# Four graph layers on one core: loads of the first edge stage moved ahead, receiver terms of the last stage in fp32

**Trace summary.** One profiled execution on the slowest core, in us unless ns is written; L12 is line 12 of the kernel. 1 busy time (PEld: TensorE's weight loads), 2 busy tenths in 40 slices (PEclk: granted clock), 3 DMA queues, 4 the chain that ended last, 5 costly groups with the idle time before them and its releaser, 6 DMA issues. The chain is left out here.

```text
span 1448.8 us, 22439 instructions
## 1 busy us (share of the span) xinstructions
PE 1167.5 (81%) x5132; PEld 578.5 (40%) x5132; DVE 1092.7 (75%) x2078; ACT 898.0 (62%) x1340; POOL 758.2 (52%) x796
## 2 busy tenths in 40 slices
PE   3556465999999999999997769997666777777776
PEld 2345453333333333333332447443542333333333
DVE  5799774788888888888885766233535999999997
ACT  2344456677777777777773457332656777767674
POOL 3477664688788878888875422366222221221220
PEclk9577777999999999999998979999797999999998
DMA  8311112455444444545551000000002333333332
GB/s 225 85 47 40 54 40 97 158 175 169 173 177 163 176 176 164 179 171 166 178 170 47 0 1 1 0 0 0 1 19 64 105 109 102 104 115 95 109 111 75
DMA packets 102642, 146.30 MB, mean 101 GB/s; under 512 B 18404, under 2 KB 57512, under 8 KB 102568
## 3 DMA queue, kind: packets, MB, share of 16 engines
q1 hardware_dynamic: 99592, 140.92, 30.2%
q10 hardware_dynamic: 2976, 4.59, 1.1%
HBM read 107.29 MB, written 38.17 MB: 100 GB/s over the span
## 5 line engine op out<-in xcount | busy, mean ns | idle before, releaser
L1543 PE MATMUL PS<-WORK,WT 128*128 128x512 f32 x448 | 220.9, 616 | 0.2 <-DVE WORK L952 0.2
L1725 PE MATMUL PS<-WORK 128*128 128x512 bf16 x576 | 144.0, 387 | 85.0 <-ACT PS L1389 82.8
L952 DVE SCALAR_TENSOR_TENSOR WORK<-PS,COLB,WORK 128x1024 f32<-128x1024 f32 x112 | 143.8, 1284 | 83.3 <-PE PS L1543 82.4
L1266 ACT ACTIVATE WORK<-PS,COLB 128x1024 f32<-128x1024 f32 x112 | 124.7, 1114 | 130.2 <-PE PS L1568 130.2
L687 POOL TENSOR_TENSOR WORK<-WORK 128x512 f32<-128x512 f32 x112 | 142.1, 1269 | 88.9 <-DVE WORK L952 88.9
L1125 DVE SCALAR_TENSOR_TENSOR WORK<-PS,WORK 128x1024 f32<-128x1024 f32 x112 | 136.9, 1223 | 35.0 <-PE PS L1725 23.6
L1226 ACT ACTIVATE WORK<-X,STAT 128x128 f32<-128x128 f32 (+1 forms) x256 | 105.5, 485 | 76.7 <-DVE STAT L881 75.8
L957 DVE TENSOR_TENSOR WORK<-PS,WORK 128x1024 f32<-128x1024 f32 x112 | 137.2, 1225 | 13.1 <-PE PS L1554 1.6
L1389 ACT COPY PS<-WORK 128x1024 f32<-128x1024 f32 x96 | 97.7, 1018 | 73.9 <-DVE WORK L1125 72.3
L766 POOL TENSOR_TENSOR WORK<-YR,WORK 128x1024 f32<-128x1024 bf16 (+1 forms) x16 | 34.1, 2130 | 208.7 <-ACT WORK L1399 208.7
L1554 PE MATMUL PS<-WORK 128*128 128x512 bf16 x576 | 141.5, 382 | 0.0
(11 more groups left out here) (221 smaller groups left out, 2323.2 us busy)
## 6 DMA issues: line engine op xcount, KB each, us to landing
WORK<-neighbour_squares SPq DMA_DIRECT2D x112, 512.0 KB, 3.8
one_hots<-WORK SPq DMA_DIRECT2D x112, 256.0 KB, 2.9
WORK<-one_hots SPq DMA_DIRECT2D x112, 256.0 KB, 2.6
WORK<-adj_dram SPq DMA_DIRECT2D x32, 256.0 KB, 3.0
WORK<-neighbour_parts SPq DMA_DIRECT2D x448, 3.0 KB
out_dram<-X SPq DMA_DIRECT2D x16, 256.0 KB, 2.8
late_maps<-WORK SPq DMA_DIRECT2D x16, 192.0 KB
WORK<-late_maps SPq DMA_DIRECT2D x32, 64.0 KB, 1.9
```

Source lines behind the costliest of these rows:

```text
L952: nc.vector.scalar_tensor_tensor(M[w], bank(3, 2), b2c, GS, ALU.add, ALU.mult).then_inc(s_l1["prod"], 1)
L1266: nc.scalar.activation(SP[w], bank(1, 2).rearrange("p (g e) -> p g e", g=2), ACT.Exp, bias=b1c)\
L1543: last = mm(bank(3 + g), WT[:, W2, :], SP[w][:, g, :], start=True, stop=True)
L1725: last = mm(bank(2 * u + g), g4(PARTS[v][:, w, 1, :], (q // 3) * 2 + g), OHB[u][:, g * GC:(g + 1) * GC], start=False, stop=True, skip_grou ...
```

**Old kernel.**

- median of 3 runs: 1450.93 us (1447.52 to 1451.13)
- profiled execution, its own time: 1450.57 us
- its span: 1448.8 us
- busy share of PE, DVE, ACT, POOL: 81%, 75%, 62%, 52%
- mean granted TensorE clock: 0.923 of full
- PE busy in 290 to 500 us (first edge stage): 210.0 of 210 us
- DVE busy in 1200 to 1449 us (last stage): 229.3 of 249 us
- L1399, L1402: ACT cast 128x1024: 1.05 us each
- L1389: ACT seed 128x1024, idle before it: 1.02 us each, 73.9 us, of it 72.3 for DVE L1125
- L1125: DVE idle before it: 35.0 us; the longest single one, 19.91 us, at the start of the stage
- L1141: DVE maximum over 512 columns, no GpSimd beside it: 0.69 us
- L1733: PE, three bf16 products of 256 columns: 0.49 us with the pipeline's end, 0.33 from one to the next
- L1543: PE, two fp32 products of 512 columns: 1.98 us
- q = 6 product ready, taken by DVE (one batch): 1244.95, 1246.26 us

**Reference program.**

```python
h = jnp.maximum(_layernorm(x), 0.0)
x = x + _L0_gnn_ref(h, adj, ...)      # normalised adjacency times h
h = jnp.maximum(_layernorm(x), 0.0)
# L1, per graph: radial functions of e = adj, two dense maps, masked sum
g = jnp.exp(coeff * (e[..., None] - offsets) ** 2)
Wf = (ssp(g @ W1.T + b1) @ W2.T + b2) * A[..., None]
rf = jnp.einsum('bjd,fd->bjf', r, Wa)
y = jnp.einsum('bjf,bijf->bif', rf, Wf * A[..., None])
x = x + (ssp(y @ Wd1.T + bd1) @ Wd2.T + bd2)
h = jnp.maximum(_layernorm(x), 0.0)
x = x + _L2_gnn_ref(h, adj, ...)      # messages and a gated update
h = jnp.maximum(_layernorm(x), 0.0)
# L3
p, q = h @ (W[:d] - W[d:]), h @ W[d:]
out = x + jnp.max(relu(p[:, :, None] + q[:, None] + b) * adj[..., None], axis=2)
```

**Change tried.** In the first edge stage the squares and radii of steps 0 and 1 are loaded at the end of the stage ahead, into buffers placed where that stage has none; the squares of step 2 follow right behind the barrier, and the maps of batch 0 come after the first one-hot store. GpSimd squares the adjacency first, and clears the map buffers last in the lead; ScalarE does the first radial function ahead of the second cast of the split. In the last stage only the sender's term is split; the receiver's term is copied once and used in fp32, for the transposes into the seed and for the product of step q = 6, whose map is no longer cast. The four products ahead of the stage take bf16 operands.

```diff
 ...
         c = Carve()
-        AREP = [c(EC) for _ in range(4)]
+        LATER = [c(EC) for _ in range(2)]
+        AREP = [c(EC) for _ in range(2)] + LATER
+        ZB = [c(GC // 2, BF16) for _ in range(2)]
         BD = [c(GC), c(GC)]
 ...
         OHB = [c(EC // 2, BF16) for _ in range(2)]
-        ZB = [c(GC // 2, BF16) for _ in range(2)]
         EDGES_END = c.at
 ...
         c(EDGES_END)
-        PARTS = [c(3 * EC // 2, BF16).rearrange("p (k w n) -> p k w n", k=3, w=2) for _ in range(2)]
-        REM = c(EC).rearrange("p (w n) -> p w n", w=2)
+        QPARTS = [c(3 * GC // 2, BF16).rearrange("p (k n) -> p k n", k=3) for _ in range(2)]
+        REM = c(GC)
+        PSRC = [c(GC), c(GC)]
         PTL = [c(N), c(N)]
-        PTLB = [c(N // 2, BF16) for _ in range(2)]
         YT = [c(GC), c(GC)]
 ...
             sp.wait_ge(s_phase, 10)
+            def load_parts(T, q, w):
+                for g in range(2):
+                    sp.dma_start(ZB[w][g * NG:g * NG + 3, :], vb_rows[:, bass.ds(T, 1), row_of(q), g * GC:(g + 1) * GC]
+                                 .rearrange("w a e -> w (a e)")).then_inc(s_z[w], 16)
+
+            def load_squares(T, q, r):
+                sp.dma_start(AREP[r], va_rows[bass.ds(T, 1), row_of(q), :].to_broadcast([128, EC])).then_inc(s_ar[r], 16)
+
             for b in range(FIRST1, G + 5):
                 lists(b)
+                if b == G + 2:
+                    sp.wait_ge(s_va[0], 32)
+                    for k in range(2):
+                        load_squares(0, k, k)
+                        load_parts(0, k, k)
             for u in range(2):
 ...
                       .then_inc(s_bt[v], 16)
-            batch(0, 0, 18)
-
-            def load_parts(T, q, w):
-                for g in range(2):
-                    sp.dma_start(ZB[w][g * NG:g * NG + 3, :], vb_rows[:, bass.ds(T, 1), row_of(q), g * GC:(g + 1) * GC]
-                                 .rearrange("w a e -> w (a e)")).then_inc(s_z[w], 16)
+            load_squares(0, 2, 2)
 
 ...
                     sp.dma_start(ones_at[bass.ds(n, 1), :, :].rearrange("a p e -> (a p) e"), OHB[u]).then_inc(s_oh[u], 16)
+                if isinstance(n, int) and n == 0:
+                    batch(0, 0, 18)
                 if q == 6 and active(T, G) and active(T + 1, G):
 ...
                 T, q, n = edge_step(m, k + 3, 4)
-                if on(n):
+                if on(n) and k >= 0:
                     sp.wait_ge(s_l1["gs"], due(n - 3))
                     sp.sem_inc(s_passed, 1)
-                    sp.dma_start(AREP[(k + 3) % 4], va_rows[bass.ds(T, 1), row_of(q), :].to_broadcast([128, EC]))\
-                      .then_inc(s_ar[(k + 3) % 4], 16)
+                    load_squares(T, q, (k + 3) % 4)
                 T, q, n = edge_step(m, k + 4, 4)
 ...
                     load_parts(T, q, u)
-            edge_steps(sp, loads, 4, 0, 4)
+            edge_steps(sp, loads, 2, 0, 4)
             for u in range(2):
 ...
 
-            nc.gpsimd.memset(BD[0], 0.0).then_inc(s_gp, 1)
-            nc.gpsimd.memset(BD[1], 0.0).then_inc(s_gp, 1)
+            nc.gpsimd.tensor_tensor(AA[0], AT[:, 0:GC], AT[:, 0:GC], ALU.mult).then_inc(s_l1["aa"], 1)
 
 ...
                 v = (k // STEPS) % 2
+                if k == -1:
+                    nc.gpsimd.memset(BD[0], 0.0).then_inc(s_gp, 1)
+                    nc.gpsimd.memset(BD[1], 0.0).then_inc(s_gp, 1)
                 if q == 2 and active(T + 1, G):
 ...
                     nc.gpsimd.tensor_tensor(AAV[v], ATV[v], ATV[v], ALU.mult).then_inc(s_l1["aa"], 1)
-                if q == 5 and active(T + 1, G):
+                if q == 5 and k >= 0 and active(T + 1, G):
                     pool.wait_ge(s_l1["cmp"], due(T * STEPS))
 ...
                     nc.scalar.copy(RPARTS[1 - v][:, 0], R[:, gsl(T + 1)]).then_inc(s_l3["c1"], 1)
-                if q == 3 and active(T + 1, G):
+                if (q == 3 and k >= 0 or k == -1) and active(T + 1, G):
                     act.wait_ge(s_l3["r1"], due(T + 2))
 ...
                         act.wait_ge(s_l3["z"], due(T * STEPS))
-                        nc.scalar.copy(PARTS[1 - v][:, 0], YR[:, :, gsl(T + 1)]).then_inc(s_l3["c1"], 1)
+                        nc.scalar.copy(QPARTS[1 - v][:, 0], R[:, gsl(T + 1)]).then_inc(s_l3["c1"], 1)
                     if q == 2 and active(T + 1, G):
                         act.wait_ge(s_l3["r1"], due(T + 2, G))
-                        nc.scalar.copy(PARTS[1 - v][:, 1], REM).then_inc(s_l3["c2"], 1)
+                        nc.scalar.copy(PSRC[1 - v], Y[:, gsl(T + 1)])
+                        nc.scalar.copy(QPARTS[1 - v][:, 1], REM).then_inc(s_l3["c2"], 1)
                     if q == 5 and active(T + 1, G):
 ...
                         nc.scalar.copy(PT[1 - v], bank(7)).then_inc(s_l3["ptc"], 1)
-                    if q == 4 and active(T, G):
-                        act.wait_ge(s_bt[v], G * 40 + (T - v) * 40 + 80)
-                        act.wait_ge(s_l3["z"], due((T - 1) * STEPS))
-                        nc.scalar.copy(PTLB[v], PTL[v]).then_inc(s_l3["ptl"], 1)
                     T, q, n = edge_step(m, k)
 ...
                 for k in range(4):
-                    last = mm(bank(k), ident[:, :], AT[:, 0:GC], start=True, stop=True)
+                    last = mm(bank(k), identb[:, :], by_slot(identb[:, :], 1, 4), start=True, stop=True)
                 last.then_inc(s_l3["spread"], 1)
 ...
                                 for w in range(3):
-                                    last = mm(bank(2 * u + g), g4(PARTS[v][:, w, 1, :], (q // 3) * 2 + g),
+                                    last = mm(bank(2 * u + g), g4(QPARTS[v][:, w], (q // 3) * 2 + g),
                                               OHB[u][:, g * GC:(g + 1) * GC], start=False, stop=True, skip_group_check=True)
                         else:
-                            pe.wait_ge(s_l3["ptl"], due(T + 1))
+                            pe.wait_ge(s_bt[v], G * 40 + (T - v) * 40 + 80)
                             pe.wait_ge(s_l3["mul"], due(n - 1))
 ...
                                 z = bank(2 * u + b // 2)[:, (b % 2) * 256:(b % 2 + 1) * 256]
+                                mm(z, g4(PSRC[v], b), by_slot(PTL[v][:, b * VG:(b + 1) * VG], 1, NL),
+                                   start=(b % 2 == 0), stop=True, skip_group_check=True)
                                 for w in range(3):
-                                    mm(z, g4(PARTS[v][:, w, 0, :], b), by_slot(PTLB[v][:, b * VG:(b + 1) * VG], 1, NL),
-                                       start=(b % 2 == 0 and w == 0), stop=True, skip_group_check=True)
-                                for w in range(3):
-                                    last = mm(z, g4(PARTS[v][:, w, 1, :], b), OHB[u][:, b * 256:(b + 1) * 256],
+                                    last = mm(z, g4(QPARTS[v][:, w], b), OHB[u][:, b * 256:(b + 1) * 256],
                                               start=False, stop=True, skip_group_check=True)
 ...
                         for b in range(GB):
-                            for w in range(3):
-                                last = mm(g4(bank(7), b), g4(PARTS[1 - v][:, w, 0, :], b), identb[:, :],
-                                          start=(b == 0 and w == 0), stop=True, skip_group_check=True)
+                            last = nc.tensor.transpose(g4(bank(7), b), g4(PSRC[1 - v], b), ident[:, :])
                         last.then_inc(s_l3["pt"], 1)
 ...
```

More of the change, by code:

```diff
@@ L250, in build @@
         s_vm = [sem(f"maps_stored{k}") for k in range(4)]
-        s_l3 = {n: sem(f"l3_{n}") for n in ("c1", "r1", "c2", "c3", "ptl", "pt", "ptc", "seed", "spread", "rep", "z", "mul", "run", "half", "fold", "vt", "vtc", "un", "max", "tr", "x")}
+        s_l3 = {n: sem(f"l3_{n}") for n in ("c1", "r1", "c2", "c3", "pt", "ptc", "seed", "spread", "rep", "z", "mul", "run", "half", "fold", "vt", "vtc", "un", "max", "tr", "x")}
         s_o3 = [sem("l3_one_hots0"), sem("l3_one_hots1")]
@@ L765, in remainders @@
                         pool.sem_inc(s_passed, 1)
-                        nc.gpsimd.tensor_tensor(REM, YR[:, :, gsl(T + 1)], PARTS[1 - v][:, 0], ALU.subtract).then_inc(s_l3["r1"], 1)
+                        nc.gpsimd.tensor_tensor(REM, R[:, gsl(T + 1)], QPARTS[1 - v][:, 0], ALU.subtract).then_inc(s_l3["r1"], 1)
                     if q == 3 and active(T + 1, G):
                         pool.wait_ge(s_l3["c2"], due(T + 2, G))
-                        nc.gpsimd.tensor_tensor(PARTS[1 - v][:, 2], REM, PARTS[1 - v][:, 1], ALU.subtract).then_inc(s_l3["c3"], 1)
+                        nc.gpsimd.tensor_tensor(QPARTS[1 - v][:, 2], REM, QPARTS[1 - v][:, 1], ALU.subtract).then_inc(s_l3["c3"], 1)
                 edge_steps(pool, remainders, 7, 0)
```

**Predicted.** VectorE was taken to bound the last stage, TensorE the first edge stage's steady steps. Loop 20 us, last head 5.5 less about 0.5, first edge head 6: together 31, so 1450.9 - 31 = 1420 us, range 1408 to 1435.

**After the run.** The changed kernel takes 1412.13 us (median of 4, 1409.50 to 1413.53) against 1449.22 us for the kernel before (median of 4). The medians differ by 37.1 us, a ratio of 0.9744. The profiled execution took 1411.92 us, its span 1410.1 us, at a mean granted clock of 0.936.

A forecast was written before the change was run, and what follows sets the result against it.

The forecast's parts named there:

- VectorE's busy time is partly waiting.: Last stage: VectorE is hardly ever idle, but some 34 us of its busy time are collisions with GpSimd's subtractions.
- 20 us in the loop: Last stage's loop: halved GpSimd subtractions free 7 us at the first and some 13 us at the second over 16 batches.
- 5.5 us in the head of the last stage, less 0.5 for a later clock: Head of the last stage: bf16 products and a shorter split chain save 5.5 us, less about 0.5 for the clock.
- 6 us in the head of the first edge stage: Head of the first edge stage: squares loaded ahead shorten the first comparison's 8.16 us wait, saving 6 us.
- TensorE's fp32 product as the way to a loss: Last stage: receiver's fp32 term costs about 0.6 us more per batch; with starved first steps, about 1458 us; slower 0.03.

**Why the prediction was right, and where its terms were off.**

The main cause: the change made GpSimd's two subtractions in the last stage half as wide, and VectorE, which sets the pace there, stands behind them for less time. On the kernel before, with that alone changed (the receiver's term then keeps only its first bf16 part, at casts and products of the old size), 15 batch periods, each from the end of one batch's reduction to that of the next, fell from 319.23 to 298.52 us and the kernel took 0.9817 of its time; the full change has 298.75 us and 0.9763. With the subtractions made wide again in the changed kernel, the narrow maxima of VectorE (over 512 columns) went from 34.8 back to 49.3 us, their sum in the kernel before, and the periods to 313.31 us. Shorter maxima, narrow and wide (over 1024 columns), are 21.7 of the 38.7 us between the two spans; the heads of the two edge stages bring 13.3.

- **"VectorE's busy time is partly waiting."** Right. The forecast read a maximum over 512 columns that lasts 2.50 us instead of 0.69, and ends shortly after GpSimd's subtraction, as a wait that shows as work. Two runs that changed the subtractions and nothing of VectorE moved those maxima in sum by 14.5 us, one down and one back up.
- **What the trace shows of the wait.** The maxima, with both inputs in SBUF, wait for GpSimd; the masked product, with one input in PSUM, does not: its 112 records all lie between 1216 and 1226 ns, also the one at 1204.84 us that runs beside a subtraction. Which of the two waits goes by which began first: the subtraction that starts at 1209.59 us, 0.25 us before a running maximum ends, lasts 1.27 us, where the one in the head of the stage, with no maximum beside it, lasts 1.15; and the next maximum then waits for the subtraction. The Trainium skill says so in SBUF — State Buffer, section "Who interferes with whom": a VectorE instruction with two SBUF inputs contends with a GpSimd instruction that reads SBUF, one with at most one such input does not (outside VectorE's two-port modes), and the order of issue decides who is blocked. The traces agree: 2.50 us before and 1.53 after for the maximum, beside the 1.22 us of the product.
- **20 us in the loop.** Measured 20.5 over the 15 periods, and 1.3 more in the first batch, where two maxima fell from 1.59 to 1.23 and from 2.50 to 1.53 us: 21.8 in all. The forecast split it in 7 us from the first subtraction, which would end in time, and 13 from the second, which would still cost about 1 us per batch. The wide maxima lost 7.2 us, the narrow ones 14.5, and 0.84 us is left. Not foreseen: 6 of the 7 us come either way, since the shorter cast, too, lets the first subtraction start early enough; with the cast short and the subtraction wide, the wide maxima took 79.6 of 85.6 us.
- **5.5 us in the head of the last stage, less 0.5 for a later clock.** It was 6.5. The bf16 products brought 3.9 us (ScalarE's first cast 1.57 us behind the first product instead of 5.43) and the chain of splits 2.6 (8.88 to 6.27 us from the first cast to the first seed), where 3.7 and 2 were forecast (these add up to 5.7, not 5.5). The 0.5 us for the clock, which the forecast took from no row, did not show: from the first seed to the first masked product it is 3.92 us in both traces. With the fp32 products put back, the head was 3.4 us longer.
- **6 us in the head of the first edge stage.** Up to the first comparison it is 6.7 us (7.9 to 1.1 us behind the barrier) and up to the first filter product 6.8 in the two traces compared. Over all six traces this product comes 19.0 us behind the barrier in the mean without the loads ahead and 11.9 with them, 7.0 less. With this part undone the ratio rose by 0.0046, some 6.6 us.
- **TensorE's fp32 product as the way to a loss.** The forecast feared that the receiver's term in fp32 would make VectorE wait, with 1458 us if the new loads starved the first steps too. It did not matter, and the 1458 us were not added up from rows. In the changed kernel the product of the last step ends at 1199.00 us and VectorE takes it at 1200.06, so that 1.06 us of slack are left of 1.3; and the period is that of the run whose receiver's products stayed in bf16.
- **What the sum left out.** It had 31 us; the spans differ by 38.7 and the medians by 37.1. The loop and the two heads come to 35.1 us (21.8, 6.5 and 6.8), so these terms were forecast 4.1 us too small. What failed is the assumption that the rest stays where it was: 2.0 us came ahead of the barrier, 0.75 from shorter waits of VectorE for TensorE in the first batch of the last stage, and 1.0 at the end. None of the three is shown to be the change's; without them the time would have been about 1416 us. The barrier lay between 236.8 and 239.5 us in six traces, with and without the loads ahead of it. In the first batch, from 14 to 19 us behind the first masked product, the granted clock was 0.50 before and 0.81 after. At the end the last fp32 products took 2.07 us at a granted clock of 0.50 before, and 1.17 us at 0.90 after; in the changed kernel with wide subtractions they took 2.07 again.

**What to carry to other kernels.**

Where VectorE sets the pace, compare the longest record of a group with its median: a 512-column operation of 0.69 us that sometimes lasts 2.50 is waiting for GpSimd, and this time shows as busy, not as idle. Halving GpSimd's instruction then pays on VectorE even though GpSimd itself is mostly idle (49 of 249 us busy in the last stage of the kernel before). Price such a saving by the timeline of one batch, by which subtraction overlaps which maximum, and not by the widths: a shorter cast ahead of the first subtraction, with the subtraction still wide, took away 6 of the 7.2 us of that collision.

**What the runs showed that was not expected.**

The point at which TensorE's clock rises in a head moves between traces with the same code ahead of it, and this is worth some 3 us, half of the head's own gain. Windows of 4 us on TensorE, of the kernel before (window, its length, busy, granted clock, share of the DMA engines, GB/s):

```profile
246.70:250.70 4.00, 3.52 (x10) 0.50 0.72 248
250.70:254.70 4.00, 4.00 (x11) 0.50 0.59 205
254.70:258.70 4.00, 4.00 (x6) 0.50 0.55 198
258.70:262.70 4.00, 4.00 (x16) 0.95 0.02 4
```

and of the changed kernel with the first edge stage as before, whose barrier was at 237.0 instead of 238.8 us:

```profile
245.00:249.00 4.00, 4.00 (x12) 0.50 0.85 259
249.00:253.00 4.00, 4.00 (x12) 0.81 0.51 199
253.00:257.00 4.00, 4.00 (x16) 1.00 0.43 168
```

The engine is busy in all of these windows, but for 0.48 us in the first one, a wait for a load; the clock leaves its lower level (0.50, 1.2 GHz) for the upper one (2.4 GHz) near 259 us in one and within the window from 249 to 253 us in the other. From the barrier to the first filter product the same code took 20.2 and 16.8 us; the three traces with the loads ahead took 13.4, 11.2 and 11.2 us. A single trace of such a head is good to about 3 us, and the change's share in it is better read at the first comparison, which does not wait for TensorE. The stage ahead of the last shows the same: no run changed its code, and it took 290.7 and 290.8 us in two of the six traces and 293.0 to 293.4 in the others. In one of the two, the changed kernel with wide subtractions, the granted clock of 1010 to 1070 us was 0.93, where the changed kernel had 0.90. What makes the clock rise at one point or the other stays open.
